# Splitting the expert weights of a gated attention and expert block: scale and high half on ScalarE, low half on GpSimd

### Which function is being tuned?

```python
# x: 64 sequences of 64 tokens, 256 wide; 16 query heads over 8 key/value heads of 128; 8 experts, top 2
def attention(text, ctx, mask, Wq, Wk, Wv, Wo):
    q, k, v = text @ Wq, ctx @ Wk, ctx @ Wv            # split into heads
    scores = einsum('bhtd,bhsd->bhts', q, k) / sqrt(128)
    return (softmax(where(mask, scores, -inf)) @ v) @ Wo

def experts(h, gate_w, gate_b, expert_bias, w_gate_up, w_down):
    routing = softmax(h @ gate_w.T + gate_b) + expert_bias
    topk_w, topk_idx = top_k(routing, 2)               # comb holds topk_w
    for e in range(8):
        g, u = split(h @ w_gate_up[e].T, 2)            # 352 wide each
        out = out + (silu(g) * u) @ w_down[e].T * comb[:, e:e + 1]
    return out

x = x + tanh(g_xattn) * attention(layernorm(x), ...)
x = x + tanh(g_ffn) * experts(layernorm(x), ...)
```

### What does the change do?

ScalarE scales a piece into `split_tmp` and rounds it to the high half; GpSimd only subtracts. There is one temporary, so ScalarE waits before a piece until GpSimd has finished the one before. Piece `i` of expert `e` goes into turn `6 + 3e + i`, so turns 6 to 29 have one each; on ScalarE it stands between the first high half of the scaled queries and the exponentials.

```diff
-        SPLITS = {5: ((0, 0), (0, 1)), 6: ((0, 2), (1, 0)), 7: ((1, 1), (1, 2), (2, 0)), 8: ((2, 1), (2, 2))}
-        for e in range(3, E):
-            SPLITS[Q * (e - 1) + 3] = ((e, 0), (e, 1))
-            SPLITS[Q * e] = ((e, 2),)
+        PIECE_AT = {6 + 3 * e + i: (e, i) for e in range(E) for i in range(3)}
...
-        def expert_split(pool, e, i):
+        def piece_of(e, i):
 
             first, n, which = pieces[i]
+            return (3 * e + i, split_tmp[:, 0:n], ew32[:, e, first:first + n], ew16[:, e, 2 * first:2 * first + n],
+                    ew16[:, e, 2 * first + n:2 * (first + n)], f_scale[:, e, which:which + 1])
+
+        def expert_high(act, e, i):
+
+            k, tmp, full, hi, lo, scale = piece_of(e, i)
             if i == 0:
-                pool.wait_ge(s_fch, FCH * (e + 1))
-            full = ew32[:, e, first:first + n]
-            hi = ew16[:, e, 2 * first:2 * first + n]
-            lo = ew16[:, e, 2 * first + n:2 * (first + n)]
-            tmp = split_tmp[:, 0:n]
-            steps = ((tmp, full, f_scale[:, e, which:which + 1].to_broadcast([P, n]), ALU.mult), (hi, tmp, c_one[:].to_broadcast([P, n]), ALU.mult), (lo, tmp, hi, ALU.subtract))
-            for k, (out, a, b, op) in enumerate(steps):
-                pool.tensor_tensor(out, a, b, op).then_inc(s_fsp, 1)
-                pool.wait_ge(s_fsp, 9 * e + 3 * i + k + 1)
+                act.wait_ge(s_fch, FCH * (e + 1))
+            if k >= 1:
+                act.wait_ge(s_fsp, k)
+            act.activation(tmp, full, ACT.Copy, scale=scale).then_inc(s_fsa, 1)
+            act.wait_ge(s_fsa, 2 * k + 1)
+            act.activation(hi, tmp, ACT.Copy).then_inc(s_fsa, 1)
+
+        def expert_low(pool, e, i):
+
+            k, tmp, full, hi, lo, scale = piece_of(e, i)
+            pool.wait_ge(s_fsa, 2 * k + 2)
+            pool.tensor_tensor(lo, tmp, hi, ALU.subtract).then_inc(s_fsp, 1)
...
                     if q == 2 and g >= 1:
                         route_newton(pool, g - 1)
-                    for e, i in SPLITS.get(u, ()):
-                        expert_split(pool, e, i)
+                    if u in PIECE_AT:
+                        expert_low(pool, *PIECE_AT[u])
                     if q == 0 and 1 <= g < G - 1:
                         first_newton(g + 1)
...
                     if more:
                         xm_high(u + 1, 0)
+                    if u in PIECE_AT:
+                        expert_high(act, *PIECE_AT[u])
                     act.wait_ge(s_max, u + 1)
                     exponentials(u, 0)
...
-                pe.wait_ge(s_fsp, 9 * E)
+                pe.wait_ge(s_fsp, 3 * E)
```

More of the change, by code:

```diff
@@ L329, in bass_flamingo_gated_block @@
         ones_sq = sb("ones_sq", [P, P], F16)
-        c_one = sb("c_one", [P, 1])
         place = sb("place", [P, TILES], I32)
@@ L386, in bass_flamingo_gated_block @@
         s_fch = sem("expert_scale_step")
-        s_fsp = sem("expert_split_step")
+        s_fsa = sem("expert_high_step")
+        s_fsp = sem("expert_low_ready")
         s_rs = sem("stats_step")
@@ L428, in over_j @@
             return v.unsqueeze(1).to_broadcast([P, J, v.shape[-1]])
-        IOTAS = 17
+        IOTAS = 16
         RS, NW, SH, SM, TK, SL, PC = 4, 12, 2, 4, 11, 5, 2
@@ L847, in _ @@
                 made(pool.memset(c_ln[:], LN_SCALE))
-                made(pool.memset(c_one[:], 1.0))
                 made(pool.iota(place[:], pattern=[[P, TILES]], base=0, channel_multiplier=1))
```

### What did one profiled run look like?

How to read it: one execution, slowest core, us unless ns; L and a number is a source line. 1 busy time by engine, 2 the same in 40 slices (tenths; PEclk the granted TensorE clock), 3 DMA queues, 4 the chain that set the end, 5 groups by cost and what they waited for, 6 DMA issues and landing times.

```text
span 854.4 us, 20882 instructions
## 1 busy us (share of the span) xinstructions
PE 788.2 (92%) x7117; PEld 586.3 (69%) x7118; DVE 642.4 (75%) x1372; ACT 463.8 (54%) x1535; POOL 403.8 (47%) x526
## 2 busy tenths in 40 slices
PE   5689999689999999999999999789999999999994
PEld 4356676466776776777777767667767777777773
DVE  5886899987988988988888877667687555555553
ACT  1386676455776776767767765734433333333331
POOL 2012155856636636645555553234466444444444
PEclk9799999799999999999999999999999999999998
DMA  8906711003003003003002001113467544432441
GB/s 266 326 7 208 212 36 32 1 2 102 8 2 105 6 5 104 4 18 93 2 29 83 1 15 62 33 62 77 70 127 148 107 75 73 73 63 52 71 65 19
DMA packets 58791, 60.74 MB, mean 71 GB/s; under 512 B 8913, under 2 KB 52561, under 8 KB 58705
## 3 DMA queue, kind: packets, MB, share of 16 engines
q1 hardware_dynamic: 42976, 42.19, 17.9%
q0 software_dynamic: 14304, 16.87, 11.3%
q10 hardware_dynamic: 1424, 0.55, 0.3%
HBM read 36.28 MB, written 25.13 MB: 72 GB/s over the span
## 4 chain that ended last, share of the span: by engine, by line
PE 71%; DVE 16%; ACT 5%; issue 4%; POOL 2%; DMA 1%; SPq 0%; DVEq 0%; ACTq 0%; POOLq 0%
PE banks L1582 15%; PE banks L1717 15%; PE banks L1620 14%; PE banks L1735 8%; PE banks L1650 5%; PE banks L1602 4%; PE banks L1725 2%; PE banks L1634 2%; DVE big L1159 2%; DVE big L1187 2%; PE banks L1710 2%; ACT big L979 2%; ACT big L993 1%; ACT big L967 1%; DMA big<-in_wq_t 1%
## 5 line engine op out<-in xcount | busy, mean ns | idle before, releaser
L1620 PE MATMUL banks<-mn,big 128*128 128x256 f16 x1536 | 179.1, 274 | 4.3 <-DVE big L1187 4.3
L922 POOL DMA_INDIRECT out<-big,mn x78 | 121.3, 1556 | 130.4 <-DVE big L1468 116.1
L1582 PE MATMUL banks<-xt_hi,mn 128*128 128x512 f16 x512 | 161.6, 388 | 17.5 <-DVE big L1187 11.8
L979 ACT ACTIVATE big<-big,nmax 128x64 f32<-128x64 f32 x512 | 170.1, 337 | 13.6 <-DVE nmax L1174 13.6
L1620 PEld LDWEIGHTS banks<-mn,big 128*128 128x128 f16 x1536 | 150.6, 98 | 28.6 <-issue 4.9
L1717 PE MATMUL banks<-big,mn 128*128 x936 | 165.2, 313 | 4.6 <-DVE mn L1460 2.7
L1046 ACT ACTIVATE mn<-banks,t_sc 128x352 f32<-128x352 f32 x78 | 43.2, 554 | 164.9 <-PE banks L1717 164.8
L967 ACT ACTIVATE big<-banks 128x1024 f16<-128x1024 f32 x64 | 64.8, 1013 | 114.1 <-PE banks L1582 114.1
L1717 PEld LDWEIGHTS banks<-big,mn 128*128 128x128 f16 x936 | 90.0, 98 | 42.1 <-issue 7.2
L1464 DVE TENSOR_TENSOR mn<-banks,mn 128x384 f16<-128x384 f32 x78 | 43.5, 558 | 91.5 <-ACT mn L1040 91.4
L891 POOL TENSOR_TENSOR big<-big,rinv 128x1024 f32<-128x1024 f32 x32 | 60.9, 1902 | 95.8 <-DVE rinv L1181 86.9
(11 more groups left out here) (222 smaller groups left out, 1271.9 us busy)
## 6 DMA issues: line engine op xcount, KB each, us to landing
mn<-expert_rows SPq DMA_DIRECT2D x78, 129.0 KB, 2.1
big<-in_w_gu_t SPq DMA_DIRECT2D x8, 704.0 KB, 7.1
out<-x_res SPq DMA_DIRECT2D x8, 512.0 KB, 3.2
x_res<-in_x SPq DMA_DIRECT2D x7, 512.0 KB, 9.8
expert_rows<-big SPq DMA_DIRECT2D x17, 129.0 KB
big<-in_wq_t SPq DMA_DIRECT2D x4, 512.0 KB, 11.0
ctx_t_s<-in_ctx_t SPq DMA_DIRECT2D x8, 256.0 KB, 3.0
ctx_s<-in_ctx SPq DMA_DIRECT2D x8, 256.0 KB, 3.5
```

The costliest lines, as they stand in the source:

```text
L922: pool.indirect_dma_start(out_rows, bass.IndirectOffsetOnAxis(ap=xg[i][:, D + 1:D + 2].bitcast(I32), axis=0), ys[i], None, bounds_check=B ...
L979: e = act.activation(one, one, ACT.Exp, bias=nmax[:, i:i + 1], accum_out=rsum[:, i:i + 1])
L1582: mm = pe.matmul(xo_ps[:, hh, :], w[:, kc, h, :], r[:, kc, :], start=(n == 0), stop=(n == 3 * KC - 1))
L1620: mm = pe.matmul(acc[:, j, :], o[:, hh, j * P:(j + 1) * P], w[:, h, :], start=(h == 0 and n == 0 and j % 2 == 0), stop=(h == H - 1 and n = ...
```

### How long did it take before?

| | before |
|---|---|
| median of 3 runs | 857.04 us |
| the profiled execution's own time | 856.23 us |
| its span | 854.4 us |
| mean granted clock of TensorE | 0.977 |
| TensorE busy | 788.2 us, 92% of the span |
| VectorE busy | 642.4 us, 75% |
| ScalarE busy | 463.8 us, 54% |
| GpSimd busy | 403.8 us, 47% |

### What did the forecast say?

It took TensorE as busy nearly all the time in most attention turns, with one large hole in turn 6. Its terms, -8.8 + 2.0 - 2.0 - 1.0 + 7.0 = -2.8 us and perhaps another 0.7 off, gave 853.5 us, range 848.0 to 860.0.

### Did it help?

New time over old: 0.9981, so close to no change.

| | before | after |
|---|---|---|
| median of 20 runs | 857.88 us | 856.00 us |
| lowest and highest | 855.64, 860.74 us | 854.71, 859.30 us |
| the profiled execution's own time | 856.23 us | 855.82 us |
| its span | 854.4 us | 854.0 us |
| VectorE busy | 642.4 us | 635.4 us |

The ratio of after to before is 0.9981, 95% interval 0.9973 to 0.9989: about 1.6 to 1.9 us faster. GpSimd lost 66 us of work and ScalarE gained 34 us, and nearly nothing of either arrived in the time.

The account below looks back on a forecast made before the run.

Parts of the forecast that it names:

- TensorE's long wait in turn 6: Turn 6: TensorE waits 8.79 us because GpSimd's split operations hold up VectorE's four normalising operations; most of it closes.
- 2.0 kept: Turn 6: TensorE keeps a wait of about 2 us after the change.
- 2.0 of slow matmuls: Behind turn 6's wait: about a dozen slow matmuls speed up, giving an estimated 2 us.
- 1.0 in turns 7 and 8: Turns 7 and 8: relieved of GpSimd's work like turn 6, they may give 1 us.
- 1.4 us more in the turn behind each third turn: Turns 10, 14, 18, 22, 26: the subtraction may hold the normalising operations 1.4 us with nothing absorbing it, 7 us in all.
- ScalarE's 1.5 us "nearly all fits": 24 turns: ScalarE's two added operations, about 1.5 us, nearly all fit its 1.30 us idle before the output copies.
- a rival, 0.4 us more in each of 24 turns: Turns with router work: ScalarE's 1.5 us also passes through, about 863 us; chance 0.15 of slower by over 0.5%.
- 0.7 us more from fewer slow matmuls in later waits: Later holes: fewer slow matmuls follow them, perhaps another 0.7 us gone.

### Why was the prediction right about the hole and wrong about what is given back?

The attention runs in 32 turns, numbered from 0, in groups of four (first to fourth turn). A piece is a third of one expert's weights; the change puts one piece into each of turns 6 to 29.

The main cause of the outcome: relieving GpSimd in turns 6 to 8 gave 12.9 us in the traces, and spreading the pieces, one to each of 24 turns, took 12.4 us back, 7.1 us in the fourth turns, which follow a third turn, 4.6 us in the first turns and 0.7 us in turn 30. What is left in the timed runs is 1.9 us by the medians (857.88 to 856.00 us), ratio 0.9981. The prediction was 853.5 us, 3.5 us below the 857.04 it started from; the measured time lies in its range of 848 to 860, but the gain, 1.6 us by the ratio, is less than half of what was forecast.

- **That TensorE's long wait in turn 6 is VectorE held by GpSimd, and that it closes: right, but the four operations named are half of it.** VectorE's four normalising operations went from 6.13 to 2.34 us, 3.8 us of the 7.1 by which TensorE's wait fell (8.79 to 1.70). Nearly all of the rest, 3.2 us, is five tiny VectorE operations behind them: two copies of 4 elements that took 1.40 us together and then 0.23, and three operations of 2 elements that took 1.04, 1.75 and 1.28 us, of which after the change one took 1.69 and the others 0.17. With the spreading alone, GpSimd still doing all three operations of a piece, the kernel took 888.75 us against 856.60, and the normalising operations took 4.70 us in a later turn. So spreading alone does not do it: the amount of GpSimd work beside them counts. The Trainium skill, "SBUF — State Buffer", section "SBUF: two separate sides", says that VectorE and GpSimd share one pair of ports under an exclusive lock held for a whole instruction, by VectorE where it runs in a two-port mode or has two inputs in SBUF. The trace agrees: an addition of 32 elements on VectorE that started 0.11 us after a subtraction of 1.54 us on GpSimd took 1.48 us, against 0.19 alone.
- **The size of that gain: too small.** The prediction had 9.8 us (8.8, less 2.0 kept, plus 2.0 of slow matmuls, plus 1.0 in turns 7 and 8). The turns that open behind turns 6, 7 and 8 became 10.2, 1.9 and 0.8 us shorter, 12.9 in all. Turn 7 alone had been put at 8.8 us, and turns 8 and 9 at 1.0 in place of 2.6.
- **1.4 us more in the turn behind each third turn, 7 us in all: right in place, in sum by luck, incomplete in cause.** Measured were 1.0 to 1.1 us in four of the five, and 2.8 in the fifth, where 1.7 us is a stretch of half-speed matmuls; without it the sum is 5.4 us. The prediction named only the subtraction beside the normalising operations. With the subtraction cut to one column, only 0.4 us of the 1.1 came back; with ScalarE's operations cut to one column, 0.1 us or nothing; with the piece taken out of that turn, all of it (17.04 us against 17.12 before). The two delays run side by side and end within 0.5 us of each other at the reciprocal of the row sums, which VectorE takes from ScalarE's exponentials, so each hides most of the other. The clearest sign is the run that moved the subtraction ahead of the Newton steps (GpSimd's short operations for the normalising factor): the normalising operations took 1.38 us again, as before the change, and the turn behind still took 17.79 us.
- **That ScalarE's 1.5 us "nearly all fits": wrong.** The step took the 1.30 us of idle time ahead of the output copies as slack. The row sums, which VectorE wants before its own low halves, come from the exponentials ahead of that idle time; in the trace of before they were ready only 0.5 us before VectorE took them, and after the change they came 1.3 us later. With the subtraction gone, ScalarE's two operations still cost 0.7 us in a turn behind a third turn and 0.5 us in a first turn.
- **The step that failed: the first turns of a group, put at nothing.** The prediction's sum has no term there. They cost 1.1 to 1.3 us each, 4.6 us in all, since the subtraction, which now waits for ScalarE, starts among the router's short operations on VectorE, and TensorE waits for their result: a 32-element addition beside the subtraction took 1.48 us in place of 0.19. Before, GpSimd had finished its larger piece of work in that turn 0.8 us before VectorE began the router's operations. The prediction did give this path a rival, 0.4 us more in each of 24 turns because ScalarE's time passes through; measured were over 1 us in the first turns and nothing in the second turns. With the subtraction cut to one column 0.6 us of it came back in most of them (the kernel took 847.77 us), with ScalarE's operations cut to one column 0.9 us, since the subtraction then starts and ends earlier (849.12 us); in both of these times some 3 us came from shorter expert tiles behind the attention. With this term of 4.6 us alone mended the sum would have been 858.1 us; the relief that was put 3.1 us too low makes up for most of it.
- **0.7 us more from fewer slow matmuls in later waits: not seen.** Before the change, the fourth turns from turn 11 on all took 17.12 or 17.13 us, so there was nothing to gain in them; after the change one of them gained a slow stretch of 1.7 us.

Moving the subtraction ahead of the Newton steps of the third turns, into idle time of GpSimd, gave 854.80 us against 858.63 before; leaving four of the third turns without a piece gave 854.78 against 858.63. Both beat the change as made, by 2.4 and 2.7 us by their ratios. One run does not fit in time: with no piece in any third turn, the lengths of the turns were as foreseen, but the median was 856.17 us against 856.60. Its profiled execution was 3.4 us faster than the median, and why the others were slower is not known. The run that freed four third turns started its last attention turn 5.0 us earlier than the change as made, but had pieces in the last two turns, which the change leaves free, and lost 3.6 us again from there on, with TensorE waiting 3.92 us in place of 2.86 and a granted clock of 0.50 behind that wait.

### What carries over to other kernels?

Where two engines block each other, the cost of an operation lies in when it starts as well as in how long it is: here 66 us less work on GpSimd gave 1.6 us, and moving one subtraction in each third turn to an idle place gave another 2.4. Cutting an engine's work and spreading the rest evenly can bring it into places that used to be free. List, for every turn that gets new work, the operations of the other engine that will run beside it, first turns included, and put the new work where its engine waits for that other engine anyway. Idle time on an engine is slack only for what comes behind it; look at the last result that others take from it ahead of the gap.

### What did the runs show of the hardware?

- Tiny VectorE operations can be held for about the length of a GpSimd operation: 2 elements took 1.75 us where the same kind takes 0.17, and 32 elements 1.48 against 0.19. Reductions and batch statistics, and operations that read the matmul banks with one tile in SBUF, kept their usual length beside GpSimd in the same traces (1.22 us, 1.40 us, 1.28 us).
- Equal waits of TensorE did not have equal effects on its clock. In the profiled execution of after, a wait of 1.91 us was followed by two matmuls in 1.06 us, where a wait of 1.90 us in a later group was followed by two in 0.59; the granted clock was 0.66 in the 5 us behind the first, partly its lower level (1.2 GHz) and partly its upper one (2.4 GHz), and 1.00 in the 5 us that hold the second. That one stretch accounts for the 1.7 us by which turn 15 is longer than its sisters; whether other executions have one there no trace shows.

```profile
279.80 0.40 PE L1589 MATMUL banks<-xt_hi,mn 128*128 128x512 f16 x1 [1.91 <-DVE big L1194]
280.02 0.61 PE L1589 MATMUL banks<-xt_lo,mn 128*128 128x512 f16 x1
280.42 1.06 PE L1589 MATMUL banks<-xt_hi,mn 128*128 128x512 f16 x2
...
346.74 0.59 PE L1589 MATMUL banks<-xt_hi,mn 128*128 128x512 f16 x2
```
